# Loading and quantising the state-space weights in pieces, with the row statistics of X in the same stage

## The chip, the cores and the metric

The kernel runs on one core of one Trainium2 chip. The metric is the device time of one execution in microseconds (us); the time of a kernel is the median of several runs.

## What is computed

The reference is a two-layer decoder on 16 sequences of 128 tokens with 512 features. Each of its six sublayers has the form `x = x + f(layernorm(x))`: a state-space layer, a cross-attention, a mixture of experts, a gated self-attention, a latent attention and a feed-forward layer. Only the beginning of the first sublayer matters here. Its five weight matrices are quantised to 8 bits, each with one scale for the whole matrix, and so the largest magnitude of a whole matrix is needed before any element of it can be rounded:

```
def qw(w):
    s = jnp.max(jnp.abs(w)) / 127.0
    return (jnp.clip(jnp.round(w / s), -128.0, 127.0), s)
```

The matrices, as the kernel gets them (transposed on the host where that is needed), are `w_in` (512 x 2048), `w_conv` (1024 x 4), `w_xp` (1024 x 160), `w_dt` (128 x 1024) and `w_mout` (1024 x 512), all in 32-bit floats. The normalised input goes through `w_in`, a causal convolution with four taps, the projection `w_xp`, the projection `w_dt`, a scan over the time steps, and at last `w_mout`.

## The kernel before, in words

`build` runs eight stages one after the other: `stage_weights`, `stage_mamba` for each half of the 16 sequences, then one stage each for cross-attention, experts, self-attention, latent attention and the feed-forward layer. `Core.run` puts a barrier of all engines at the end of every stage, so no instruction of a stage starts before the last one of the stage ahead has ended, on whatever engine.

**`stage_weights`** prepares the five weights. 128 partitions hold the rows; `w_in` is stored as KD = 4 blocks of 2048 columns, 8192 columns in all, `w_out` as CD = 8 blocks of 512, 4096 in all. What each engine does, in the order in which its queue holds it:

- SyncE issues one DMA for each weight (lines 240 and 242) in the order `w_in`, `w_conv`, `w_xp`, `w_dt`, `w_out`, and then one for the first eight tiles of X (line 243). Each has a semaphore of its own.
- VectorE waits for one weight after the other and takes the largest magnitude of each partition, one instruction a weight (line 277). It fills in five constants (280), waits for GpSimd, makes the scales (282 to 285) and then rounds each weight to 8 bits, one instruction a weight (line 289). A tail of small instructions follows (291 to 304) that prepares A, the skip factor and two masks.
- GpSimd makes the identity matrices, waits for all five maxima and takes the largest over the partitions (line 270, `partition_all_reduce`).
- ScalarE loads small tensors through its own DMA queue, takes an exponential, and then casts each rounded weight to bf16 (line 257), one instruction a weight, each waiting for the rounding of the whole weight. TensorE does nothing in this stage.

**`stage_mamba`** begins, in both halves, with the layer norm of eight tiles of X, each 128 x 512. In half 0 SyncE also stores the bf16 `w_in` to memory (line 343). VectorE clears the pads of the convolution's input (349), runs `ln_stats_dve`, which takes the statistics of the eight tiles in a loop (`bn_stats`, line 176) and combines them in small instructions with two SBUF inputs and others, with a square root on ScalarE between them (line 202). Then VectorE rounds a tile (line 358), ScalarE casts it (397), TensorE transposes it (426) and VectorE copies the transposed tile out (364), in turn for eight tiles. Beside that, GpSimd builds the diagonal matrices of the convolution from `wq_cv`, eight instructions (line 387). TensorE starts the input projection (line 435) only after it has waited for all eight transposed tiles and for all eight of GpSimd's instructions:

```
pe.wait_ge(diag_ready, CD)
staggered(pe, CD, [(2, conv), (0, hs), (3, gate)])
```

From there the projection, the convolution (448), the activation and the roundings run as a pipeline over eight blocks of channels.

## Time and profile before

| what | value |
|---|---|
| median of 3 runs | 3713.24 us (3712.74 to 3714.73) |
| the profiled execution's own time | 3712.4 us |
| its span, first to last instruction | 3710.4 us |
| mean granted clock of TensorE | 0.920 |
| stage_weights, 0 to 49.15 us | VectorE busy 25.46 us, ScalarE 14.35 us, GpSimd 1.57 us, TensorE 0 |
| half 0 up to the end of its input projection, 49.15 to 116.5 us | TensorE busy 48.52 us, VectorE 40.18 us, ScalarE 33.25 us, GpSimd 9.30 us |
| the rest, 116.5 to 3710.4 us | the scan of half 0, half 1 and the other stages |

A line of the timeline gives the start and the duration in us, the engine (SPq is SyncE's queue), the line of the kernel, the operation and its tiles, and in brackets how long the engine was idle before it and what ended that. Names differ a little from the code: `w_q` is a rounded weight, `conv_diag` the diagonal matrices, `x` the rounded tile of X. PE is TensorE, DVE is VectorE, ACT is ScalarE, POOL is GpSimd.

### The profile page before, as it was taken

What the parts mean: (1) busy time and instruction counts of PE and PEld (TensorE: products, weight loads), DVE (VectorE), ACT (ScalarE), POOL (GpSimd) and SP (SyncE); (2) the same over time, 40 slices, a digit from 0 to 9 for tenths busy, and PEclk for the clock granted to TensorE, in tenths of its full rate; (3) what the DMA queues carried; (4) which work ended last, traced back from release to release, by engine and by line L of the source; (5) the groups of instructions that cost most, each with busy time, mean ns of one, the idle gap of its engine ahead of it and who ended that gap; (6) DMA issues with size and microseconds to landing.
All of it is one profiled execution on the core that took longest, in us unless ns stands there. A gap on an engine that the chain in (4) does not pass through costs nothing. (4 is left out here: it accounts for less than half of the span.)

```text
span 3710.4 us, 63952 instructions
## 1 busy us (share of the span) xinstructions
PE 3146.2 (85%) x17690; PEld 1932.6 (52%) x17690; DVE 2817.3 (76%) x4812; ACT 1583.9 (43%) x2879; POOL 1855.5 (50%) x1253
## 2 busy tenths in 40 slices
PE   2479976599889816569999999997999999969999
PEld 1168852488667614336656565663455555534444
DVE  5779976899777566277978788895888888884555
ACT  3667736677444313113333343443555545432111
POOL 1289951799701016343534334333878888750221
PEclk9689987799999757779999999998999999988999
DMA  3100011000010225311010100112111111110001
GB/s 128 46 1 1 0 46 46 1 1 0 27 48 20 105 85 190 69 56 41 0 40 0 40 0 26 50 20 59 38 34 37 34 36 35 28 40 26 25 25 45
DMA packets 143730, 143.50 MB, mean 39 GB/s; under 512 B 96510, under 2 KB 106222, under 8 KB 140818
## 3 DMA queue, kind: packets, MB, share of 16 engines
q1 hardware_dynamic: 138098, 133.71, 11.6%
q0 software_dynamic: 3920, 8.44, 1.2%
q8 instruction: 49, 0.80, 0.1%
q10 hardware_dynamic: 1616, 0.16, 0.0%
q14 instruction: 47, 0.39, 0.0%
HBM read 100.67 MB, written 20.64 MB: 33 GB/s over the span
## 5 line engine op out<-in xcount | busy, mean ns | idle before, releaser
L739 DVE TENSOR_TENSOR_SCAN X<-wq_in,pair 128x1024 f32<-128x1024 f32 x256 | 562.4, 2265 | 49.6 <-ACT wq_in L704 24.5
L781 POOL TENSOR_TENSOR X<-X,cbc 128x1024 f32<-128x1024 f32 x256 | 539.8, 2136 | 22.8 <-DVE X L739 20.0
L833 PE MATMUL pair<-X,ident_f 128*128 128x256 f32 x2048 | 486.7, 381 | 14.4 <-POOL X L781 14.4
L1092 PE MATMUL pair<-arena 128*128 (+2 forms) x1472 | 450.5, 324 | 15.6 <-DMA arena<-arena 3.5
L1093 PE MATMUL pair<-arena 128*128 (+2 forms) x1472 | 453.8, 324 | 0.0
L1094 PE MATMUL pair<-arena 128*128 (+2 forms) x1472 | 450.5, 324 | 0.0
L833 PEld LDWEIGHTS pair<-X,ident_f 128*128 128x128 f32 x2048 | 371.2, 191 | 65.0 <-POOL X L781 19.9
L704 ACT ACTIVATE wq_in<-dt,A 128x508 f32 (+1 forms) x512 | 325.2, 707 | 131.7 <-DVE X L739 131.5
L1922 POOL TENSOR_TENSOR arena<-arena,minus_half 128x5 f32<-128x5 f32 x64 | 103.2, 1613 | 482.7 <-DVE arena L2043 482.7
L1092 PE MATMUL pair<-arena,zh 128*128 (+2 forms) x768 | 268.1, 349 | 25.7 <-POOL arena L1796 23.4
L2452 POOL TENSOR_TENSOR arena<-arena 128x512 f32<-128x512 f32 x192 | 243.6, 1270 | 86.7 <-DVE arena L2482 86.6
L1093 PE MATMUL pair<-arena,zh 128*128 (+2 forms) x768 | 268.4, 350 | 0.0
L1094 PE MATMUL pair<-arena,zl 128*128 (+2 forms) x768 | 268.1, 349 | 0.0
L2482 DVE TENSOR_TENSOR arena<-pair,arena 128x512 f32<-128x512 f32 x384 | 251.0, 682 | 6.8 <-POOL arena L2458 2.3
L2458 POOL TENSOR_TENSOR arena<-arena 128x512 bf16<-128x512 f32 x192 | 220.1, 1159 | 50.0 <-ACT arena L2422 49.7
L1092 PEld LDWEIGHTS pair<-arena 128*128 128x128 bf16 (+1 forms) x1472 | 144.2, 98 | 136.9 <-issue 5.6
L1094 PEld LDWEIGHTS pair<-arena 128*128 128x128 bf16 (+1 forms) x1472 | 144.2, 98 | 113.7 <-issue 0.7
L1093 PEld LDWEIGHTS pair<-arena 128*128 128x128 bf16 (+1 forms) x1472 | 144.1, 98 | 111.0 <-issue 1.3
L2491 DVE SCALAR_TENSOR_TENSOR X<-pair,arena,X 128x512 f32 (+1 forms) x256 | 189.2, 742 | 1.0 <-PE pair L1094 1.0
L822 PE MATMUL pair<-b_diag,dtuT 128*128 128x256 bf16 x1024 | 156.8, 277 | 13.7 <-DVE X L739 11.4
L2422 ACT ACTIVATE arena<-arena 128x512 bf16<-128x512 f32 x192 | 120.4, 627 | 80.4 <-POOL arena L2452 80.3
L2616 POOL TENSOR_TENSOR ff_wh<-ff_wf,zero 128x1536 bf16<-128x1536 f32 x11 | 30.2, 2747 | 227.4 <-PE pair L1094 227.2
(394 smaller groups left out, 7221.7 us busy)
## 6 DMA issues: line engine op xcount, KB each, us to landing
arena<-in_w_qkv SPq DMA_DIRECT2D x4, 2560.0 KB, 8.9
ff_wf<-in_ff_w SPq DMA_DIRECT2D x11, 768.0 KB, 4.3
cbc<-c_rows SPq DMA_DIRECT2D x8, 1024.0 KB, 7.6
ex_wf<-in_ex_w SPq DMA_DIRECT2D x8, 1024.0 KB, 5.8
arena<-in_w_latent SPq DMA_DIRECT2D x16, 512.0 KB, 3.6
ex_kept<-kept_counts SPq DMA_DIRECT2D x7, 1024.0 KB, 9.2
expert_sums<-moe_zeros SPq DMA_DIRECT2D x1, 4864.0 KB, 14.7
w_in_f<-in_w_in SPq DMA_DIRECT2D x1, 4096.0 KB, 13.3
```

The source lines that it names most:

```text
L704: ins = act.activation(out[:, :, n, 1:], src[:, :, 1:], ACT.Exp, scale=col(at(c.A, i), nq * SN + n))
L739: dve.tensor_tensor_scan(hst[:, k % RING, :], a, PR[k % 2][:], 0.0, ALU.mult, ALU.add).then_inc(h_ready, 1)
L781: g.tensor_tensor(hst[:, k % RING, :], hst[:, k % RING, :], cbc[:, nq, b0 * SN * P:(b0 + 2) * SN * P], ALU.mult).then_inc(hc_ready, 1)
L822: ins = pe.matmul(out[:, :, hh * HP:(hh + 1) * HP], dtuT[:, s, (b0 + b) * 2 + hh, :], bdiag[:, b0 + b, hh, nq * SN:(nq + 1) * SN, :], star ...
L833: ins = pe.matmul(out, c.ident_f[:], src[:, :, n, :], start=False, stop=(nq == NST // SN - 1 and p == 1 and n == SN - 1))
L1092: pe.matmul(out, lh, rh, start=start, stop=False)
L1093: pe.matmul(out, lh, rl, start=False, stop=False)
L1094: return pe.matmul(out, ll, rh, start=False, stop=stop)
L2452: g.tensor_tensor(A[:, n, :], A[:, n, :], B[:, n, :], ALU.add).then_inc(y_ready, 1)
L2458: g.tensor_tensor(yl[:, s * NQC + n, :], A[:, n, :], yh[:, s * NQC + n, :], ALU.subtract).then_inc(yl_ready, 1)
L2482: ins = dve.tensor_tensor(rows(buf[:, chunk, :]), src, repeated(tab[:, which, chunk, :], 4), ALU.mult)
L2491: dve.scalar_tensor_tensor(xt, b_out[j % 2], at(rsum, i % 4)[:, j:j + 1], xt, ALU.mult, ALU.add).then_inc(x_done, 1)
```

## The change

The DMA of `w_in` becomes four, one for each block of 128 rows, each with its semaphore; that of `w_out` becomes two halves. The order of the DMAs becomes `w_in` (4), `w_out` (2), `w_xp`, `w_dt`, `w_conv`, X. The maxima of `w_in` and `w_out` are taken by pieces and brought together by two small instructions. The rounding and the cast of `w_in` go by four pieces; the other weights are rounded and cast whole. The statistics of X for half 0 move from `stage_mamba` into `stage_weights`, between the roundings and the tail, as eight instructions written out, and `ln_stats_dve` gets an argument to leave its loop out. Half 1, and the other users of `ln_stats_dve`, keep the loop.

```diff
--- before.py
+++ after.py
@@ -168,14 +168,13 @@
         self.sems = []
 
 
-def ln_stats_dve(dve, step, x, st, var, std_ready, var_ready, mean, rstd, tiles, n_ready, eps):
-
-
-    base = step.base + step.n
-    with dve.Fori(0, tiles) as t:
-        dve.bn_stats(st[:, bass.ds(t, 1), :].rearrange("p a b -> p (a b)"),
-                     x(t)).then_inc(step.sem, 1)
-    step.n += tiles
+def ln_stats_dve(dve, step, x, st, var, std_ready, var_ready, mean, rstd, tiles, n_ready, eps, stats_made=False):
+
+    if not stats_made:
+        with dve.Fori(0, tiles) as t:
+            dve.bn_stats(st[:, bass.ds(t, 1), :].rearrange("p a b -> p (a b)"),
+                         x(t)).then_inc(step.sem, 1)
+        step.n += tiles
     step.wait()
     ev, od = st[:, :, 0:3], st[:, :, 3:6]
     m2 = var[:, 0, :]
@@ -206,7 +205,10 @@
 
 
     nc = c.nc
-    ld_w = [c.sem(f"mw_{n}_loaded") for n in ("in", "conv", "x", "dt", "out")]
+    ld_in = [c.sem(f"mw_in{k}_loaded") for k in range(KD)]
+    ld_out = [c.sem(f"mw_out{k}_loaded") for k in range(2)]
+    ld_w = [c.sem(f"mw_{n}_loaded") for n in ("conv", "x", "dt")]
+    parts_ok, stats_ok = c.sem("absmax_parts_ready"), c.sem("row_stats_ready")
     ld_s, ld_x = c.sem("mw_small_loaded"), c.sem("x_loaded")
     ident0, ident_ok = c.sem("ident_zeroed"), c.sem("ident_ready")
     am_ok, amr_ok = c.sem("absmax_ready"), c.sem("absmax_all_ready")
@@ -221,6 +223,13 @@
         ws = [w_in, w_cv, w_xp, w_dt, w_out]
         q8 = [c.sb(f"w_q8_{i}", list(w.shape), I8, ctx=tmp) for i, w in enumerate(ws)]
         am = c.sb("absmax", [P, 5], ctx=tmp)
+        am_in, am_out = c.sb("absmax_in", [P, KD], ctx=tmp), c.sb("absmax_out", [P, 2], ctx=tmp)
+
+        def in_part(ap, k):
+            return ap[:, k * 2 * DIN:(k + 1) * 2 * DIN]
+
+        def out_part(ap, k):
+            return ap[:, k * (CD // 2) * D:(k + 1) * (CD // 2) * D]
         amr = c.sb("absmax_all", [P, 5], ctx=tmp)
         wsc = c.sb("w_scale", [P, 5], ctx=tmp)
         inv = c.sb("w_inv_scale", [P, 5], ctx=tmp)
@@ -231,15 +240,17 @@
         with nc.Block() as block:
             @block.sync
             def _(sp):
-                for i, (w, src) in enumerate(((w_in, d["w_in"].rearrange("(k p) n -> p k n", p=P)),
-                               (w_cv, d["w_conv"].rearrange("(k p) n -> p k n", p=P)),
-                               (w_xp, d["w_xp"].rearrange("(k p) n -> p k n", p=P)),
-                               (w_dt, d["w_dt"]),
-                               (w_out, d["w_mout"].rearrange("(k p) n -> p k n", p=P)))):
-                    if w is w_dt:
-                        sp.dma_start(w[:], src).then_inc(ld_w[i], 16)
-                    else:
-                        sp.dma_start(w[:].rearrange("p (k n) -> p k n", n=src.shape[2]), src).then_inc(ld_w[i], 16)
+                for k in range(KD):
+                    sp.dma_start(in_part(w_in, k), d["w_in"][k * P:(k + 1) * P]).then_inc(ld_in[k], 16)
+                rows = CD * P // 2
+                for k in range(2):
+                    sp.dma_start(out_part(w_out, k).rearrange("p (k n) -> p k n", n=D),
+                                 d["w_mout"][k * rows:(k + 1) * rows].rearrange("(k p) n -> p k n", p=P)).then_inc(ld_out[k], 16)
+                sp.dma_start(w_xp[:].rearrange("p (k n) -> p k n", n=XP),
+                             d["w_xp"].rearrange("(k p) n -> p k n", p=P)).then_inc(ld_w[1], 16)
+                sp.dma_start(w_dt[:], d["w_dt"]).then_inc(ld_w[2], 16)
+                sp.dma_start(w_cv[:].rearrange("p (k n) -> p k n", n=TAPS),
+                             d["w_conv"].rearrange("(k p) n -> p k n", p=P)).then_inc(ld_w[0], 16)
                 sp.dma_start(c.X[:, 0:HT, :], d["x"][0:HT].rearrange("b t d -> t b d")).then_inc(ld_x, 16)
                 sp.wait_ge(ld_x, 16)
 
@@ -252,8 +263,11 @@
                 act.dma_start(c.ssm_ln_w[:], d["ssm_ln_w"]).then_inc(ld_s, 16)
                 act.wait_ge(ld_s, 80)
                 act.activation(flat(c.A[:]), flat(c.A[:]), ACT.Exp).then_inc(a_ok, 1)
-                for i in range(5):
-                    act.wait_ge(q8_ok, i + 1)
+                for k in range(KD):
+                    act.wait_ge(q8_ok, k + 1)
+                    act.activation(in_part(outs[0], k), in_part(q8[0], k), ACT.Copy).then_inc(wb_ok, 1)
+                for i in range(1, 5):
+                    act.wait_ge(q8_ok, KD + i)
                     act.activation(outs[i], q8[i][:], ACT.Copy).then_inc(wb_ok, 1)
 
             @block.gpsimd
@@ -272,9 +286,20 @@
             @block.vector
             def _(dve):
                 step = Steps(dve, dstep)
-                for i, w in enumerate(ws):
-                    dve.wait_ge(ld_w[i], 16)
-                    dve.tensor_reduce(am[:, i:i + 1], w[:], AX.X, ALU.max,
+                for k in range(KD):
+                    dve.wait_ge(ld_in[k], 16)
+                    dve.tensor_reduce(am_in[:, k:k + 1], in_part(w_in, k), AX.X, ALU.max,
+                                      apply_absolute_value=True).then_inc(parts_ok, 1)
+                for k in range(2):
+                    dve.wait_ge(ld_out[k], 16)
+                    dve.tensor_reduce(am_out[:, k:k + 1], out_part(w_out, k), AX.X, ALU.max,
+                                      apply_absolute_value=True).then_inc(parts_ok, 1)
+                dve.wait_ge(parts_ok, KD + 2)
+                dve.tensor_reduce(am[:, 0:1], am_in[:], AX.X, ALU.max).then_inc(am_ok, 1)
+                dve.tensor_reduce(am[:, 4:5], am_out[:], AX.X, ALU.max).then_inc(am_ok, 1)
+                for i in (2, 3, 1):
+                    dve.wait_ge(ld_w[i - 1], 16)
+                    dve.tensor_reduce(am[:, i:i + 1], ws[i][:], AX.X, ALU.max,
                                       apply_absolute_value=True).then_inc(am_ok, 1)
                 for i in range(5):
                     step(dve.memset(c.mcoef[:, i:i + 1], unit[i]))
@@ -284,9 +309,13 @@
                 step(dve.reciprocal(inv[:], wsc[:]))
                 step(dve.tensor_tensor(c.mcoef[:], c.mcoef[:], wsc[:], ALU.mult))
                 step.wait()
-                for i, w in enumerate(ws):
-
-                    dve.tensor_scalar(q8[i][:], w[:], inv[:, i:i + 1], None, ALU.mult).then_inc(q8_ok, 1)
+                for k in range(KD):
+                    dve.tensor_scalar(in_part(q8[0], k), in_part(w_in, k), inv[:, 0:1], None, ALU.mult).then_inc(q8_ok, 1)
+                for i in range(1, 5):
+                    dve.tensor_scalar(q8[i][:], ws[i][:], inv[:, i:i + 1], None, ALU.mult).then_inc(q8_ok, 1)
+                dve.wait_ge(ld_x, 16)
+                for t in range(HT):
+                    dve.bn_stats(c.st[:, t, :], c.X[:, t, :]).then_inc(stats_ok, 1)
                 dve.wait_ge(a_ok, 1)
                 step(dve.tensor_scalar(flat(c.A[:]), flat(c.A[:]), -1.0, None, ALU.mult))
                 dve.wait_ge(ld_s, 80)
@@ -349,7 +378,7 @@
                 dve.memset(hsp[:, :, :, 0:TAPS - 1], 0.0).then_inc(steps, 1)
                 step.n += 1
                 ln_stats_dve(dve, step, lambda t: at(c.X, t + T0), c.st[:, 0:HT], c.var[:, :, 0:HT],
-                             std_ready, var_ready, c.mean[:, 0:HT], c.rstd[:, 0:HT], HT, 1, LN_EPS)
+                             std_ready, var_ready, c.mean[:, 0:HT], c.rstd[:, 0:HT], HT, 1, LN_EPS, stats_made=half == 0)
                 step(dve.tensor_scalar(c.rstd[:, 0:HT], c.rstd[:, 0:HT], 1.0 / S_IN, None, ALU.mult))
                 step.wait()
```

## Rows read from the trace of the kernel before

**Rows 1.** The page, busy time of each engine over the whole span.
```profile
PE 3146.2 (85%) x17690; PEld 1932.6 (52%) x17690; DVE 2817.3 (76%) x4812; ACT 1583.9 (43%) x2879; POOL 1855.5 (50%) x1253
```
**Rows 2.** DMA issues of 0 to 60 us: KB each, us from issue to landing.
```profile
w_out_f<-in_w_mout SPq DMA_DIRECT2D x1, 2048.0 KB, 10.3
X<-in_x SPq DMA_DIRECT2D x1, 2048.0 KB, 15.2
...
w_xp_f<-in_w_xp SPq DMA_DIRECT2D x1, 640.0 KB, 15.5
...
w_cv_f<-in_w_conv SPq DMA_DIRECT2D x1, 16.0 KB, 13.9
```
**Rows 3.** Timeline of stage_weights, SyncE's queue.
```profile
1.33 0.50 SPq L242 DMA_DIRECT2D w_cv_f<-in_w_conv  x1
...
1.87 8.58 SPq L242 DMA_DIRECT2D w_xp_f<-in_w_xp  x1
...
13.70 0.44 SPq L242 DMA_DIRECT2D w_out_f<-in_w_mout  x1
...
14.18 1.22 SPq L243 DMA_DIRECT2D X<-in_x  x1
```
**Rows 4.** Timeline of stage_weights, VectorE and ScalarE.
```profile
14.10 8.69 DVE L277 TENSOR_REDUCE absmax<-w_in_f 128x1 f32<-128x8192 f32 x1 [14.10 <-DMA w_in_f<-in_w_in]
...
22.80 1.48 DVE L277 TENSOR_REDUCE absmax<-w_xp_f 128x1 f32<-128x1280 f32 x1
24.19 1.21 DVE L277 TENSOR_REDUCE absmax<-w_dt_f 128x1 f32<-128x1024 f32 x1
25.31 4.41 DVE L277 TENSOR_REDUCE absmax<-w_out_f 128x1 f32<-128x4096 f32 x1
...
30.78 4.49 DVE L289 TENSOR_SCALAR w_q<-w_in_f,w_inv_scale 128x8192 int8<-128x8192 f32 x1
35.18 0.23 DVE L289 TENSOR_SCALAR w_q<-w_cv_f,w_inv_scale 128x32 int8<-128x32 f32 x1
35.30 7.03 ACT L257 ACTIVATE wq_in<-w_q 128x8192 bf16<-128x8192 int8 x1 [19.48 <-DVE w_q L289]
...
39.05 0.22 DVE L291 TENSOR_SCALAR A<-A 128x128 f32<-128x128 f32 x1
...
39.98 0.29 DVE L304 COPY half_sel<-ident_b 128x128 bf16<-128x128 bf16 x2
42.23 0.21 ACT L257 ACTIVATE wq_cv<-w_q 128x32 f32<-128x32 int8 x1
...
44.46 3.60 ACT L257 ACTIVATE wq_out<-w_q 128x4096 bf16<-128x4096 int8 x1
```
**Rows 5.** Timeline of the start of stage_mamba, half 0.
```profile
49.15 1.28 ACT L202 ACT_TABLE_LOAD   x1 [1.09 <-PEq L167]
...
49.53 4.84 DVE L176 BATCH_NORM_STATS2 ln_stats<-X  x8 [0.17 <-issue]
...
56.02 1.00 DVE L358 TENSOR_SCALAR x<-X,ln_mean,ln_rstd 128x512 int8<-128x512 f32 x2
...
56.62 9.30 POOL L387 TENSOR_TENSOR conv_diag<-ident_b,wq_cv 128x512 bf16<-128x512 bf16 x8 [26.35 <-issue]
...
68.11 3.59 PE L435 MATMUL pair<-xqT,wq_in 128*128 128x512 bf16 x8 [0.52 <-DVE xqT L364]
...
73.08 1.90 PE L435 MATMUL pair<-xqT,wq_in 128*128 128x512 bf16 x8 [1.38 <-DVE hs L371]
```
**Rows 6.** Line 387 by itself, GpSimd's queue: durations in ns, first and last start.
```profile
L387 POOLq MODIFY_POOL_CONFIG  x2: 11/11/11, 49.2 to 49.3; - x2
```
**Rows 7.** Timeline of the start of stage_mamba, half 1.
```profile
532.97 8.02 POOL L387 TENSOR_TENSOR conv_diag<-ident_b,wq_cv 128x512 bf16<-128x512 bf16 x8 [22.41 <-SPq L325]
...
542.29 1.00 DVE L358 TENSOR_SCALAR x<-X,ln_mean,ln_rstd 128x512 int8<-128x512 f32 x2
...
553.03 3.55 PE L435 MATMUL pair<-xqT,wq_in 128*128 128x512 bf16 x8 [0.52 <-DVE xqT L364]
```

## The prediction

> **What bounds the kernel now.** I read the page first, for the engines' shares: TensorE is busy 85% of the span, and VectorE and GpSimd have large shares too [rows 1]. That average says nothing about this change, which touches only the first 68 us, in most of which TensorE does nothing. What counts there is the order of the work, and since every stage ends in a barrier, a microsecond taken off the last engine of a stage comes off the whole time. So I read next, for the first 68 us, the DMA issues with their time to landing, SyncE's queue, and the timeline of VectorE, ScalarE and GpSimd.
>
> The DMAs land one after the other: w_conv at 1.33 + 13.9 = 15.2 us, w_xp at 1.87 + 15.5 = 17.4, w_out at 13.70 + 10.3 = 24.0, X at 14.18 + 15.2 = 29.4 [rows 2, 3]. X's 2048 KB took the 5.4 us between the last two, and w_out is as large, so w_dt had landed at 24.0 - 5.4 = 18.6. VectorE stood idle until w_in landed at 14.1, then took 8.69 us for its maximum and from there on was behind the DMAs: w_out was there at 24.0, its maximum began at 25.31 and ended at 29.7 [rows 4]. The scales were ready 1.06 us later, and rounding began at 30.78. ScalarE could cast w_in only when all of it was rounded, from 35.30, and its last cast ended at 44.46 + 3.60 = 48.06. That is the end of the stage; VectorE had been done at 40.27. The next stage began at 49.15, 1.09 us later. There 4.84 us of row statistics stood ahead of everything, the first tile was rounded at 56.02, and TensorE's projection began at 68.11, held by the eighth transposed tile [rows 5]. GpSimd's eight diagonal blocks began only at 56.62 and ended at 65.92: they were 2.2 us from being what TensorE waited for.
>
> **The change, part by part.**
>
> *Loads.* The bytes are the same, and so the last weight should land at 24.0 and X at 29.4 as before, only in another order. w_in's last piece lands at 14.1, w_out's halves (2.7 us each) at 16.8 and 19.5, w_xp (17.4 - 15.2 = 2.2) at 21.7, w_dt (1.2) at 22.9, w_conv (1.1) at 24.0. The four added DMAs cost about 0.5 us each on SyncE's queue, as w_conv's issue did [rows 3], beside the transfers. The 8.58 us that w_xp's issue took there is a wait for room; X's issue now stands behind w_conv's, and a stall there is a rival below.
>
> *Maxima.* Between the rows of 8192 and 4096 columns lies 1.045 us per 1000 columns with 0.13 fixed, so a piece of 2048 takes 2.27 [rows 4]. The pieces of w_in arrive about every 2.6 us, so three are hidden and the last ends at 16.4. w_out's second half goes from 19.5 to 21.8. The wait for the six pieces has the rest of VectorE's queue behind it, but falls on the engine's own work: I give it and the two joins 0.3 together, to 22.1. Then w_xp 1.4, w_dt 1.1, w_conv 0.2 (each start overlaps the end before by 0.09): 24.8 in place of 29.7. It can't be below 24.2, when w_conv has landed, nor above 29.7 unless the pieces bring nothing. GpSimd's part and the scales keep their 1.06: rounding begins at 25.8, **5.0 us** earlier.
>
> *Rounding and casts.* Three more instructions cost VectorE 3 x 0.12 (0.2 fixed, less the overlap). w_in takes 4.40 + 0.36, to 30.6, and the rest as between 35.18 and 39.05, to 34.4. ScalarE begins after the first piece, at 25.8 + 1.3 = 27.1, not after all of it: 3.2 us more. Its casts of 2048 columns take 1.79 from start to start (from 7.03 and 3.60), 7.2 for four, to 34.3; the other weights as before, 42.23 to 48.06, to 40.1 [rows 4].
>
> *Statistics.* Eight instructions at 4.84 / 8 = 0.6 us [rows 5] follow the roundings on VectorE: 34.4 to 39.2. X has then been there for 5 us, so the added wait is free; queued behind it is only the tail, 1.2 us (39.05 to 40.27), on which nothing but the barrier depends. VectorE ends at 40.4 and is now the last, 0.3 after ScalarE. So of 4.84 us nearly all lies beside the casts. The stage ends at 40.4 in place of 48.06, **7.7 us** less, and the next begins at 41.5.
>
> *What is late next.* Without the loop the first tile is rounded 4.9 us sooner against the stage's start. The square root needs ScalarE's table, loaded 1.28 us into the stage, about when the small combining instructions end, so this costs nothing. The eight tiles would be transposed 18.96 - 4.9 = 14.1 us after the stage's start. But TensorE also waits for GpSimd. In half 0 GpSimd reconfigured at 49.2 [rows 6] and started its first block only 7.47 us after the stage's start, with nothing named that held it; in half 1, with no such instruction, it started 0.02 us after ScalarE's first [rows 7]. I read that as a load of code after the `partition_all_reduce` of the stage before; it does not depend on VectorE, so it stays. The eight blocks took 9.30 us beside the roundings of X and 8.02 in half 1; half beside them, I take 9.0. With 0.1 for the semaphore TensorE starts 7.47 + 9.0 + 0.1 = 16.6 us into the stage instead of 18.96: **2.4 us** less, and the other 2.5 of the statistics are lost.
>
> The Trainium skill bears on this: GPSIMD Engine Reference, section Instruction dispatch, puts the first call after a `MODIFY_POOL_CONFIG` at about 6 us of loading that no instruction shows. By its 5.95 us the gain would be an estimated 1.5 us more; the trace's 7.4 decides.
>
> The first eight matmuls of the projection took 3.59 us and the next eight 1.90 [rows 5]. TensorE now stands 2 to 3 us idle ahead of them. If that leaves one more group at the slow pace, it costs 1.7 us; since half 1 shows the same 3.55 from its first group [rows 7], I take 0.
>
> **The sum.** 5.0 + 3.2 - 0.2 (more instructions) - 0.3 (VectorE last) = 7.7, and 2.4: 10.1 us off the profiled execution's 3712.4, so 3702.3. The median of the runs is 0.8 higher; from it, 3703.1.
>
> **The rivals.**
>
> *GpSimd does not hold TensorE.* Its late start came from something that moves along, such as the store of w_in, or is shorter. Then TensorE starts 14.1 us into the stage: 12.6 us gained, 3700.6. Against it: the reconfiguration stands exactly at the stage's start, and half 1 lacks both. Chance 0.09.
>
> *GpSimd starts at once.* That is worse. In half 1 it ran from the stage's start, VectorE's first tile was rounded 9.3 us after, when GpSimd was done, and TensorE started 20.1 us after it, although the statistics ended long before [rows 7]. Then the removed loop is worth nothing, TensorE starts 1.1 us later in its stage than before, and 6.6 us are left: 3706.6. The Trainium skill, SBUF — State Buffer, section Who interferes with whom, has the rule: a VectorE instruction with two SBUF inputs contends with GpSimd's reads, one with a single input does not by itself. Rows 7 agree by their 9.3. Chance 0.05, as nothing removes the reconfiguration.
>
> *The pieces do not do what they say.* If the four transfers of w_in share the DMA engines and all land near 14.1, VectorE has the same 15.6 us of maxima ahead of it and 0.3 more. Rounding starts at 31.1, and only the casts and the statistics gain: the stage is 2.4 us shorter, with 2.4 after it 4.8, or 3708.4. For it speaks that one transfer runs on all DMA engines; against it, that the DMAs of before landed strictly in order [rows 2, 3]. Chance 0.11.
>
> *Slower.* SyncE's issue of a load of 1024 rows once took 8.58 us [rows 3]. If w_xp, w_dt, w_conv and X each stall that long, from 3.6 on, X's issue ends at 37.9 and it lands 15.2 later, at 53.1. VectorE's statistics and its tail wait there; the stage ends at 59.1, 11 us later than before, and with the 2.4 the kernel takes 3721.9. It costs from a landing of X at 34.4 on, and outweighs the gain from 44.5 on. Against it: only w_xp's issue was so long, and X's took 1.22. Chance 0.05.
>
> **How the numbers follow.** The forecast has 0.70. A measurement of this kernel can tell about 0.2%, 7.4 us, from no change, so faster means below 3705.8. The forecast is there but for 0.02 (the slow group, with a stall of some us), and so is the first rival: 0.77. Within 0.2% are the second and third rivals and those 0.02: 0.18. Slower: 0.05. The range goes down to 3699, below the first rival by the spread of the runs, and up to 3708, the second with one slow group. It leaves out the slower case, most of the third and a little of the tails.
>
> **What would show it.** In the profile after: a w_in piece's maximum starting well before 14.1; rounding from about 25.8; ScalarE's first cast near 27.1; the statistics at 34.4 with no wait for X; the second stage from 41.5; GpSimd's first block 7.5 us after it; TensorE's projection from about 58.1, with GpSimd named as what ended its wait. From 116.5 - 10 us on the traces should agree. I am wrong if rounding starts after 28, if X is waited for, if TensorE waits for the eighth tile, or if the difference changes after the projection, for then something other than the order of this work is in play.

## The result, and the profile after

The changed kernel takes 3703.34 us (median of 10 runs, 3701.76 to 3705.54) against 3713.33 for the kernel before (10 runs, 3711.98 to 3717.04). The ratio is 0.9973, with a 95% interval of 0.9963 to 0.9982: 10.0 us, or 0.27%, faster. The prediction had 3703.1. The profiled execution took 3703.79 us, with a span of 3701.8, which is only 8.6 less than the 3710.4 of before. Where the other 1.4 us went turns out to matter below.

The timeline of the weights stage, SyncE's queue, VectorE and ScalarE, of the changed kernel:

```profile
6.34 2.29 DVE L291 TENSOR_REDUCE absmax_in<-w_in_f 128x1 f32<-128x2048 f32 x1 [6.34 <-DMA w_in_f<-in_w_in]
8.97 2.29 DVE L291 TENSOR_REDUCE absmax_in<-w_in_f 128x1 f32<-128x2048 f32 x1 [0.35 <-DMA w_in_f<-in_w_in]
...
11.53 2.29 DVE L291 TENSOR_REDUCE absmax_in<-w_in_f 128x1 f32<-128x2048 f32 x1 [0.27 <-DMA w_in_f<-in_w_in]
14.12 2.29 DVE L291 TENSOR_REDUCE absmax_in<-w_in_f 128x1 f32<-128x2048 f32 x1 [0.31 <-DMA w_in_f<-in_w_in]
...
16.59 3.88 SPq L254 DMA_DIRECT2D X<-in_x  x1
17.14 2.29 DVE L295 TENSOR_REDUCE absmax_out<-w_out_f 128x1 f32<-128x2048 f32 x1 [0.73 <-DMA w_out_f<-in_w_mout]
...
20.22 2.29 DVE L295 TENSOR_REDUCE absmax_out<-w_out_f 128x1 f32<-128x2048 f32 x1 [0.80 <-DMA w_out_f<-in_w_mout]
...
26.42 4.87 DVE L313 TENSOR_SCALAR w_q<-w_in_f,w_inv_scale 128x2048 int8<-128x2048 f32 x4
27.74 7.31 ACT L268 ACTIVATE wq_in<-w_q 128x2048 bf16<-128x2048 int8 x4 [8.00 <-DVE w_q L313]
...
35.08 4.84 DVE L318 BATCH_NORM_STATS2 ln_stats<-X 128x6 f32<-128x512 f32 x8
...
37.18 3.60 ACT L271 ACTIVATE wq_out<-w_q 128x4096 bf16<-128x4096 int8 x1
...
40.75 0.29 DVE L333 COPY half_sel<-ident_b 128x128 bf16<-128x128 bf16 x2
```

These answer to [rows 3, 4]. The maxima of w_in's pieces start at 6.34, 8.97, 11.53 and 14.12, each when its piece lands (the bracket names the DMA), so the DMAs do land one after the other. The two halves of w_out are there at 17.14 and 20.22. Rounding starts at 26.42 in place of 30.78, ScalarE's first cast at 27.74 in place of 35.30, and the statistics follow the roundings at 35.08 with no idle time before them: X had landed at 16.59 + 13.0 = 29.6.

The DMA issues of the same kernel in its first 52 us (KB each, us to landing), which answer to [rows 2]:

```profile
w_in_f<-in_w_in SPq DMA_DIRECT2D x4, 1024.0 KB, 8.7
w_out_f<-in_w_mout SPq DMA_DIRECT2D x2, 1024.0 KB, 15.0
X<-in_x SPq DMA_DIRECT2D x1, 2048.0 KB, 13.0
...
ssm_ln_w<-in_ssm_ln_w ACTq DMA_DIRECT2D x1, 80.0 KB, 16.4
```

The timeline of the start of half 0, and after it line 416, the old 387, by itself, which answer to [rows 5, 6]:

```profile
42.19 1.28 ACT L201 ACT_TABLE_LOAD   x1 [1.41 <-PEq L167]
...
44.17 1.00 DVE L387 TENSOR_SCALAR x<-X,ln_mean,ln_rstd 128x512 int8<-128x512 f32 x2
...
49.17 8.69 POOL L416 TENSOR_TENSOR conv_diag<-ident_b,wq_cv 128x512 bf16<-128x512 bf16 x8 [23.25 <-issue]
...
58.00 3.57 PE L464 MATMUL pair<-xqT,wq_in 128*128 128x512 bf16 x8 [2.71 <-POOL conv_diag L416]
...
62.95 3.59 PE L464 MATMUL pair<-xqT,wq_in 128*128 128x512 bf16 x8 [1.38 <-DVE hs L400]
```

```profile
L416 POOLq MODIFY_POOL_CONFIG  x2: 11/11/11, 42.3 to 42.3; - x2
```

The stage begins at 42.19 in place of 49.15, and TensorE's projection at 58.00 in place of 68.11: 10.1 us sooner, as forecast. What ended TensorE's wait is now named as GpSimd's diagonal blocks, where it was the eighth transposed tile. One thing came otherwise than forecast: the second group of eight matmuls took 3.59 us like the first, where it had taken 1.90 in [rows 5]. The projection of the next step of the half (x times w_xp, line 597 before, 626 after) began at 116.50 before and at 108.06 here: of 10.1 us, 8.4 were left. The prediction had named a change of the difference after the projection as a sign that something other than the order of this work is in play, and that sign is here.

To compare the experiments I use three moments of each trace: the start of the state-space stage (ScalarE's table load), the start of the projection, and the start of that next step. They carry the change's effect without what the rest of the kernel adds.

| kernel | rounding starts | stage starts | projection starts | second group, us | next step starts | median of runs |
|---|---|---|---|---|---|---|
| before | 30.78 | 49.15 | 68.11 | 1.90 | 116.50 | 3713.33 |
| changed | 26.42 | 42.19 | 58.00 | 3.59 | 108.06 | 3703.34 |
| e5, control | 26.95 | 42.72 | 58.53 | 3.29 | 108.29 | 3704.14 |
| e12, control | 27.05 | 42.82 | 58.64 | 1.90 | 106.90 | 3704.05 |

### The profile page after: what moved, and what is told of

It is laid out like the page before. It is cut to its first block and busy times, and to the rows that moved or that the text cites. A ratio compares the mean times of both kernels' runs of the same rounds, so it can differ in the third digit from the quotient of the medians.

```text
span 3701.8 us, 63691 instructions
## 1 busy us (share of the span) xinstructions
PE 3131.7 (85%) x17446; PEld 1932.9 (52%) x17690; DVE 2818.8 (76%) x4821; ACT 1584.1 (43%) x2882; POOL 1855.0 (50%) x1253
## 5 line engine op out<-in xcount | busy, mean ns | idle before, releaser
L1122 PE MATMUL pair<-arena 128*128 (+2 forms) x1469 | 452.6, 324 | 4.8
L1123 PE MATMUL pair<-arena 128*128 (+2 forms) x1470 | 449.6, 324 | 0.2
L1121 PE MATMUL pair<-arena 128*128 128x512 bf16 (+2 forms) x1382 | 419.4, 320 | 16.3 <-DVE X L2520 3.6
L1121 PE MATMUL pair<-arena,zh 128*128 (+2 forms) x738 | 257.0, 348 | 27.9 <-POOL arena L1825 24.1
L1122 PE MATMUL pair<-arena,zh 128*128 (+2 forms) x766 | 267.7, 349 | 1.6
```

The lines of the kernel that those rows point to most:

```text
L1121: pe.matmul(out, lh, rh, start=start, stop=False)
L1122: pe.matmul(out, lh, rl, start=False, stop=False)
L1123: return pe.matmul(out, ll, rh, start=False, stop=stop)
```

## The experiments

They were run in three sets, each on one chip with the kernel before beside it; its medians were 3714.5 (e1 to e4), 3714.37 (e5 to e8) and 3713.7 (e9 to e12). The second and the third set have the changed kernel in them too (e5 and e12, the controls). The first set has not: its medians are read by their distance from the kernel before, which is 10.0 us for the changed kernel.

### e1 and e11: TensorE's wait for GpSimd put where its data is used

```diff
                 def conv(i, s):
+                    if isinstance(i, int) and i == 0:
+                        pe.wait_ge(diag_ready, CD)
                     pe.wait_ge(hsp_ready, i + 1)
...
-                pe.wait_ge(diag_ready, CD)
                 staggered(pe, CD, [(2, conv), (0, hs), (3, gate)])
```

> The changed kernel, but TensorE waits for GpSimd's eight diagonal blocks ahead of the first convolution, and not ahead of the projection. Theory (GpSimd holds TensorE from 55.3 to 58.0 us, and the idle stretch costs a second slow group of eight matmuls): the projection starts at about 55.4, its first eight matmuls take 3.6 us and the next eight 1.9, GpSimd's blocks are done (57.9) before the first convolution wants them, and the next stage of the half (line 626 in the changed kernel, 108.06 there) starts 2.6 + 1.7 = 4.3 us sooner, near 103.8; the kernel takes about 3699. Rival (the slow pace ends at a fixed moment near 66 us, whatever TensorE did before): the second group and the first convolution are slow too, and of the 2.6 us nothing is left: 107 to 108, 3702 to 3703. Rival (GpSimd is not what holds TensorE): the projection starts at 58.0 as before.

> The kernel of e1 again, beside a control on the same chip. Theory: the next stage of the half starts at 103.9 to 104.4 us as in e1, 3.8 to 4.2 before the control's; of that, 2 to 4 us are left at the end, since the later stages differed by up to 3.3 us between kernels in which nothing of theirs was changed: 1 to 4 us less than the control's median. Rival (what is gained here is all given back at the later rises of TensorE's clock): the control's median.

The timeline of TensorE and GpSimd in e1:

```profile
49.96 8.64 POOL L416 TENSOR_TENSOR conv_diag<-ident_b,wq_cv 128x512 bf16<-128x512 bf16 x8 [23.91 <-SPq L354]
...
55.56 0.13 PEld L464 LDWEIGHTS pair<-xqT,wq_in 128*128 128x128 bf16 x2 [0.78 <-DVE xqT L393]
...
60.44 1.90 PE L464 MATMUL pair<-xqT,wq_in 128*128 128x512 bf16 x8 [1.38 <-DVE hs L400]
...
62.17 1.91 PE L479 MATMUL pair<-hsp,conv_diag 128*128 128x512 bf16 x8
...
103.86 3.62 PE L627 MATMUL pair<-wq_xp,u 128*128 128x160 bf16 x32 [1.65 <-PEq L354]
```

The projection started at 55.56, held by the eighth tile again, so GpSimd was what held it in the changed kernel, and the first convolution found the blocks done soon enough (58.60, against a start at 62.17). The second group was fast, and the next step began at 103.86, as expected. The repeat, e11, had the projection at 55.85 and a slow second group, here from its timeline:

```profile
60.83 3.59 PE L464 MATMUL pair<-xqT,wq_in 128*128 128x512 bf16 x8 [1.38 <-DVE hs L400]
```

Its next step began at 105.94, though TensorE had stood idle for only 0.5 us. The rival of the fixed moment falls as well, since the fast pace came at 60.4 or before in e1 and near 64 in e11. The medians are 3702.12 in e1, where 3699 had been expected, and 3701.37 in e11; the control beside e11 has 3704.05. They lie 12.4 and 12.3 us under the kernel before beside them, where the changed kernel lies 10.0 under its own: a gain of about 2.4, near the 2.4 to 2.8 us by which the projection starts earlier, and without the 1.7 us of a second group. e11 is 2.7 us under its control; its ratio to the kernel before is 0.9967 (0.9955 to 0.9979), an interval that overlaps that of the changed kernel.

### e2: TensorE kept busy ahead of the projection

```diff
+                for _ in range(6):
+                    pe.matmul(PR[3][:, 0:512], c.wq_in[:, 0, 0:P], xqT[:, 0, 0:512], start=True, stop=True)
                 pe.wait_ge(diag_ready, CD)
```

> The changed kernel with six matmuls of 512 columns (about 2.6 us) into an unused bank ahead of TensorE's wait for GpSimd, so that TensorE is busy where it stood idle. The projection must start at 58.0 as in the changed kernel. Theory (idle time ahead of the projection makes more of it run at the slow pace): the first or at least the second group of eight takes 1.9 us in place of 3.6, and the next stage of the half starts 1.7 to 3.4 us sooner than 108.06; the kernel takes 3700 to 3701.7. Rival (the moment decides, not TensorE's past): both groups take 3.6 us and the kernel takes 3703.3.

The six matmuls ran from 56.02 and the projection from 58.56. Its first group took 3.11 us and its second 1.90, and the next step began at 106.47. That is what the theory of idle time asks for, but e12 shows the same second group with nothing in the idle time, so the profile does not decide it. The median speaks against the theory: 3704.59, where 3700 to 3701.7 had been expected, is 9.9 us under the kernel before, and the changed kernel without the six matmuls is 10.0 under. Nor did the projection start where it does without them: the six, at the slow pace, held it until 16.2 us after the stage's start in place of 15.8.

### e3 and e4: the statistics left where they were, and the statistics moved alone

e3 is the changed kernel with `stats_made` never set and this taken out; e4 is the kernel before with this put in, and the loop left out in half 0:

```diff
                 dve.wait_ge(ld_x, 16)
                 for t in range(HT):
                     dve.bn_stats(c.st[:, t, :], c.X[:, t, :]).then_inc(stats_ok, 1)
```

> The changed kernel with the row statistics of X left in the state-space stage, so that only the loads, maxima, rounding and casts by pieces are new. Theory: VectorE ends about 36.2, ScalarE's casts end the stage at 40.8, the next begins at about 41.9, TensorE's projection starts 18.9 later at 60.8, held by the eighth transposed tile, with only one slow group; the next stage of the half starts at 109.2, 1.2 us later than in the changed kernel: the kernel takes about 3704.5. By that the moved statistics bring 1.2 us of their 4.84. Rival (the statistics bring the 3 us by which TensorE started earlier against its stage): 3706.5, with the projection starting at 61 and two slow groups, so the next stage at 111.

> The kernel before with nothing changed but the row statistics of X, moved to VectorE behind the roundings of the weights stage. Theory: the stage still ends with ScalarE's casts at 48.06, since VectorE ends near 45.1; GpSimd's first block starts 7.0 to 7.5 us after the next stage's start and TensorE's projection 15.8 to 16.6 after it, at 65.0 to 65.7, with two slow groups; the next stage of the half starts at 115.1 to 115.8 in place of 116.50: 0.7 to 1.4 us gained, 3712 to 3712.6. Rival (no second slow group): 2.4 to 3.1 us gained. Rival (GpSimd does not hold TensorE): 4.9 gained.

The stage's start, the statistics and the projection in the timeline of e3, and then of e4:

```profile
41.96 1.28 ACT L201 ACT_TABLE_LOAD   x1 [1.13 <-PEq L167]
...
42.35 4.84 DVE L175 BATCH_NORM_STATS2 ln_stats<-X  x8 [0.17 <-issue]
...
61.08 3.59 PE L461 MATMUL pair<-xqT,wq_in 128*128 128x512 bf16 x8 [0.52 <-DVE xqT L390]
```

```profile
38.93 4.84 DVE L292 BATCH_NORM_STATS2 ln_stats<-X 128x6 f32<-128x512 f32 x8
...
49.03 1.28 ACT L201 ACT_TABLE_LOAD   x1 [1.09 <-PEq L167]
...
64.85 3.57 PE L438 MATMUL pair<-xqT,wq_in 128*128 128x512 bf16 x8 [2.71 <-POOL conv_diag L390]
```

e3's stage began at 41.96 and its projection at 61.08, 3.1 us later than in the changed kernel. Its median is 3706.91, 7.6 under the kernel before on that chip. e4's stage began at 49.03, practically as before: the statistics, at 38.93, lay wholly beside the casts. Its projection, at 64.85, started 3.3 us sooner than before, and its median, 3711.01, is 3.5 lower, though its interval (0.9983 to 1.0001) does not exclude no change. So at the projection the moved statistics bring 3.1 to 3.3 us of their 4.84 from either side, and the rest of the change 7.0; the two medians agree within their spread. The expectations charged the statistics with a second slow group and so put them at about 1 us. In these profiles it was so, e3 with a fast second group and its next step at 109.47, e4 with a slow one (3.59) and at 114.92; the medians do not show it.

### e5 and e12: the changed kernel again

> The changed kernel itself, as the measure for the others of this chip. All theories: the next stage of the half starts at 108.1 us, and the time is 10 us (0.27%) under the kernel before, give or take 1.

> The changed kernel itself again, as the control of this chip: next stage of the half at 108.1 to 108.3 us. If the second group of eight matmuls is at the slow pace by the chance of the moment and not by TensorE's idle 2.7 us (e8 had the idle time and only one slow group), this execution may as well show 106.4 to 106.6.

TensorE's first groups in e12:

```profile
58.64 3.46 PE L464 MATMUL pair<-xqT,wq_in 128*128 128x512 bf16 x8 [2.71 <-POOL conv_diag L416]
...
63.48 1.90 PE L464 MATMUL pair<-xqT,wq_in 128*128 128x512 bf16 x8 [1.38 <-DVE hs L400]
```

It is the same kernel as the changed one, with the same 2.7 us idle and GpSimd named as its end, and the second group took 1.90 us. e12's next step began at 106.90, where the changed kernel's was at 108.06 with its projection 0.64 us sooner. So the slow second group comes and goes between executions of one kernel, and the 1.7 us of the first profile are not a fixed cost of the change. That the change has no part in it is not shown. These are all fourteen profiles, each one execution:

| TensorE ahead of the projection | second group, us |
|---|---|
| idle 2.7 us, held by GpSimd | changed 3.59, e5 3.29, e12 1.90, e4 3.59, e8 1.90, e9 3.59, e10 3.48 |
| idle 0.5 us, held by the eighth tile | before 1.90, e1 1.90, e11 3.59, e3 1.90, e6 1.90, e7 1.90 |
| busy with the six matmuls | e2 1.90 |

The slow group stands in five of seven with the longer idle time and in one of six with the shorter. That is a leaning, with too few executions to prove it. The medians show no charge for it: 10.0, 10.2 and 9.7 us (changed, e5, e12), for projections 10.1, 9.6 and 9.5 sooner. But what such a leaning would cost, about 1 us, is less than they can tell.

### e6 and e7: what delays GpSimd

```diff
                 g.partition_all_reduce(amr[:], am[:], P, ABSMAX).then_inc(amr_ok, 1)
+                g.tensor_tensor(warm[:], c.mhalf[:], c.mhalf[:], ALU.mult)
```

e7 has this and, ahead of the diagonal blocks, `g.wait_ge(xq8_ready, 1)`.

> The changed kernel with one small two-input instruction on GpSimd behind the partition_all_reduce of the weights stage, so that what delayed its first diagonal block is over when the state-space stage begins. Theory (GpSimd's 7 us are a load that follows the change of configuration, and VectorE's instructions with two SBUF inputs wait for GpSimd's): the first block starts within 0.1 us of the stage's start, VectorE's small combining instructions wait for about one block each, the first tile is rounded 6 to 7 us after the stage's start in place of 2.0, TensorE's projection starts at 59 to 60 in place of 58.0 but with one slow group, and the next stage of the half starts at 107.5 to 108.5. Harder form of the theory (nothing of VectorE's gets through before the last block): first tile at 51.5, projection at 62.3, next stage at 110.6. Rival (the 7 us have another cause, such as the store of w_in): the first block starts at about 49.2 as before.

> As the one before, and GpSimd's first block waits for VectorE's first rounded tile, so that the blocks do not meet the small combining instructions. Theory: the first block starts at about 44.8 and the last ends near 54; the eight tiles, rounded beside the blocks, take the 12 us that they took in the kernel before, so the projection starts at about 56.2, held by the eighth tile and no more by GpSimd, with one slow group; the next stage of the half starts at 104.5 us, 3.6 sooner than in the changed kernel. Rival (the second slow group does not hang on TensorE's idle time): 106.2.

GpSimd and VectorE in the timeline of e6:

```profile
25.70 0.41 POOL L285 PARTITION_ALL_REDUCE absmax_all<-absmax  x1 [23.42 <-DVE absmax L304]
...
33.39 2.03 POOL L286 TENSOR_TENSOR pool_warm<-minus_half 128x8 f32<-128x8 f32 x1 [7.28 <-issue]
...
42.41 8.22 POOL L418 TENSOR_TENSOR conv_diag<-ident_b,wq_cv 128x512 bf16<-128x512 bf16 x8 [6.99 <-POOLq L167]
...
42.63 0.85 DVE L184 TENSOR_TENSOR ln_var<-ln_stats 128x8 f32<-128x8 f32 x1
43.40 0.16 DVE L185 TENSOR_TENSOR ln_var<-ln_stats 128x8 f32<-128x8 f32 x1
43.49 1.01 DVE L186 TENSOR_TENSOR ln_var<-ln_stats 128x8 f32<-128x8 f32 x1
44.53 0.96 DVE L188 TENSOR_SCALAR ln_mean<-ln_var 128x8 f32<-128x8 f32 x1
...
45.49 1.01 DVE L190 TENSOR_SCALAR ln_var<-ln_var 128x8 f32<-128x8 f32 x1
...
48.52 2.40 DVE L389 TENSOR_SCALAR x<-X,ln_mean,ln_rstd 128x512 int8<-128x512 f32 x2
```

The small added instruction (line 286) stood idle for 7.28 us after the `partition_all_reduce`, with no DMA of w_in's store anywhere near, and the diagonal blocks then started 0.02 us after the stage. The delay belongs to the first ordinary instruction after the `partition_all_reduce`; it moved with it. Between 6.9 and 7.6 us passed from the stage's start to the first block in all twelve profiles without that instruction. The Trainium skill, GPSIMD Engine Reference, section Instruction dispatch, puts about 6 us of code loading on the first call to a freshly loaded GpSimd kernel, counted from the `MODIFY_POOL_CONFIG`. The runs agree with such a cost, at about 7 us here; that code is what takes the time, no run shows.

The first tile's rounding began at 48.52, 6.1 us after the stage's start, and the projection at 59.85, 1.3 later than in the control of the set (next step at 108.21, median 3704.92). Starting GpSimd early is no gain, as the second rival said, although milder: five of VectorE's small instructions took 0.85 to 1.01 us in place of 0.17, about one block each (8.22 / 8 = 1.03), and none stood for all eight. Half 1 of the kernel before shows the same, and the second rival could have been priced from it: the statistics ran beside the blocks there at full speed (4.85 us, to 538.16), and then three instructions were drawn out. The first and the last of them in its timeline:

```profile
538.19 0.83 DVE L185 TENSOR_TENSOR ln_var<-ln_stats 128x8 f32<-128x8 f32 x1
...
539.94 1.07 DVE L187 TENSOR_TENSOR ln_var<-ln_stats 128x8 f32<-128x8 f32 x1
```

The first tile's 9.3 us in [rows 7] were thus 5.2 to the end of the statistics and some 3 in these instructions, not a wait until GpSimd was done. In e6 the drawn-out ones were not only those with two inputs: line 188 (0.96 us) and line 190 (1.01) have one, and took 0.17 in the changed kernel. So my reading of the rule was too narrow. The same section of the Trainium skill, SBUF — State Buffer, Who interferes with whom, also names `tensor_scalar` among the operations that can take the shared pair.

In e7 the blocks ran from 45.33 for 8.98 us and the eighth tile held the projection, at 57.22, 1.0 later than expected, since roundings beside blocks took 0.92 to 1.42 us. The next step began at 105.11, 3.2 sooner than in the control; 1.3 of that is the earlier projection and the rest a faster pace of the first two groups (3.09 and 1.90 against 3.57 and 3.29), which comes and goes. The median is 3701.95, 2.2 under the control's and 12.4 under the kernel before: as much as moving TensorE's wait, and as there GpSimd no longer holds the projection.

### e8: w_in rounded and cast as a whole

```diff
-                for k in range(KD):
-                    act.wait_ge(q8_ok, k + 1)
-                    act.activation(in_part(outs[0], k), in_part(q8[0], k), ACT.Copy).then_inc(wb_ok, 1)
-                for i in range(1, 5):
-                    act.wait_ge(q8_ok, KD + i)
+                for i in range(5):
+                    act.wait_ge(q8_ok, i + 1)
                     act.activation(outs[i], q8[i][:], ACT.Copy).then_inc(wb_ok, 1)
```

with VectorE's roundings whole in the same way.

> The changed kernel with w_in rounded and cast as a whole again; loads and maxima by pieces as in the changed kernel. Theory: rounding starts at 26.4, ScalarE's first cast at 30.9, its last ends at 43.7 and so the stage, the next one begins at 44.8 in place of 42.2, all after it as in the changed kernel: the next stage of the half starts at 110.7, 2.6 us later. Rival (VectorE, with the statistics, is what ends the stage, so the casts are hidden): no change, 108.1.

```profile
26.32 4.49 DVE L310 TENSOR_SCALAR w_q<-w_in_f,w_inv_scale 128x8192 int8<-128x8192 f32 x1
...
30.84 7.03 ACT L268 ACTIVATE wq_in<-w_q 128x8192 bf16<-128x8192 int8 x1 [11.20 <-DVE w_q L310]
```

These lines of its timeline show the cast starting when all of w_in is rounded, 4.52 us after the rounding began, where it is 1.32 in the changed kernel. The stage began at 44.74 and the projection at 60.56, 2.6 us later than in the changed kernel and 2.0 later than in the control, whose rounding began 0.6 later. The next step, at 108.93, missed the expected 110.7, because this execution too had a fast second group. The median is 3707.68, 3.5 over the control's. From the start of rounding to the next stage e8 took 18.4 us and the control 15.8: the pieces of rounding and cast are worth these 2.6 us. The median's other 0.9 is within the spread of the runs.

### e9 and e10: the old order of the loads, and w_in in one

e9 has the DMAs and maxima of `w_conv`, `w_xp` and `w_dt` ahead of those of w_out's halves again. e10:

```diff
-                for k in range(KD):
-                    sp.dma_start(in_part(w_in, k), d["w_in"][k * P:(k + 1) * P]).then_inc(ld_in[k], 16)
+                sp.dma_start(w_in[:].rearrange("p (k n) -> p k n", n=2 * DIN), d["w_in"].rearrange("(k p) n -> p k n", p=P)).then_inc(ld_in[0], 16)
...
-                for k in range(KD):
-                    dve.wait_ge(ld_in[k], 16)
-                    dve.tensor_reduce(am_in[:, k:k + 1], in_part(w_in, k), AX.X, ALU.max,
+                dve.wait_ge(ld_in[0], 16)
+                dve.tensor_reduce(am_in[:, 0:1], w_in[:], AX.X, ALU.max,
```

> The changed kernel with the DMAs and the maxima in the order of the kernel before (w_in in its four pieces, w_conv, w_xp, w_dt, w_out in its two halves), so that w_out comes last. Theory (the DMAs land in the order in which they are issued, and what VectorE has to do behind the last large load is what counts): w_out's second half lands near 24, its maximum ends near 26.4, rounding starts at 27.6 to 27.9 in place of 26.4 to 26.9, the state-space stage begins 1.1 us later than in the control, and TensorE's projection too, near 59.4. Rival (only the pieces matter): no change.

> The changed kernel with w_in loaded by one DMA and its maximum taken by one instruction; order of the loads, halves of w_out, rounding and casts by pieces as in the changed kernel. Theory: the maximum of w_in runs from 14.1 to 22.8, all maxima end near 30, rounding starts at 31.0 as in the kernel before in place of 26.4 to 26.9, and the state-space stage begins 4.3 us later than in the control, near 46.8; the projection starts near 62.6. Rival (the new order of the loads is what brings the 4.4 us): rounding starts at 26.5 to 28.

The maxima and the start of rounding in the timeline of e10:

```profile
14.31 8.69 DVE L289 TENSOR_REDUCE absmax_in<-w_in_f 128x1 f32<-128x8192 f32 x1 [14.31 <-DMA w_in_f<-in_w_in]
...
22.91 4.47 DVE L293 TENSOR_REDUCE absmax_out<-w_out_f 128x1 f32<-128x2048 f32 x2
...
31.30 4.87 DVE L311 TENSOR_SCALAR w_q<-w_in_f,w_inv_scale 128x2048 int8<-128x2048 f32 x4
```

In one piece, w_in's maximum runs from 14.31 to 23.0 and everything waits behind it. Rounding starts at 31.30 and the stage at 47.07, 4.25 us after the control's 42.82, and the median, 3709.38, is 5.3 over the control's 3704.05. In e9 w_out's second half was there at 24.23 and rounding started at 27.82; the stage began at 43.59, 0.8 us after the control's (1.1 had been expected), and the median is 3705.54, 1.5 over. So of the 4.4 us by which rounding starts earlier, the pieces of w_in are the most, and the order brings 0.8. What the halves of w_out bring by themselves was not tried.

## Why the prediction was right, and where its steps were off

- *Loads and maxima.* 5.0 us were forecast for the start of rounding; it was 4.4 (30.78 to 26.42). The strict order of the DMAs held, and w_in's pieces came as computed. The mis-sized term is w_out: its halves took 3.0 and 3.1 us and not 2.7 each. In that stretch a small load of ScalarE's queue, `ssm_ln_w`, landed too, at 2.98 + 16.4 = 19.4. It is likely, though not tested, that those loads took the time.
- *Rounding and casts.* 3.2 us forecast for the earlier first cast, less 0.2 for more instructions. ScalarE's start moved by 7.56 us, 4.36 of it from the rounding's start, so 3.2; e8 shows that it comes from the pieces.
- *Stage's end.* 7.7 us forecast, 7.0 measured, off by the maxima's 0.6 and by a barrier that opened 1.15 us after VectorE's last instruction in place of 1.09. VectorE was the last engine, by 0.3, as forecast.
- *Statistics.* Removed from the path 4.9 us, and 2.5 of them lost to GpSimd was the forecast; 1.8 were lost (15.8 us from the stage's start to the projection, from 18.96). That GpSimd holds the projection is shown by e1, what the statistics bring by e3 and e4, and that GpSimd's delay is paid at its first ordinary instruction by e6. Two sizes were off: the first block came 6.98 us into the stage and not 7.47, which differs by that much between executions, and the eight took 8.69 and not 9.0.
- *The second slow group* was given a price of 1.7 us and taken as 0. Of three profiled executions of the kernel two paid it (3.59 and 3.29) and one did not (1.90). As a forecast of the first trace the step missed. For the median the 0 fits, but the runs do not show that it is right. The reason given, half 1's single slow group, was a weak one: its projection is held by the eighth tile after 0.52 us of idle time [rows 7], not by GpSimd.
- *The sum.* 10.1 us were forecast for the kernel, and so for the projection's start, and 10.1 found, but as 7.0 + 3.1 and not 7.7 + 2.4. Over its whole span the profiled execution is only 8.6 us shorter, since it paid for the slow group. That two errors of 0.7 us cancelled is luck, and so is part of how close the median came (3703.34 against 3703.1), for its runs spread over 3.8 us.
- *After the projection* I said that the traces should agree, and in the changed kernel they do: from the next step on its span has 3593.7 us and the kernel before 3593.9. Between the projection and that step they do not: 1.7 us of slow pace lie there. Nor does the agreement behind it hold for every execution: e1, e2 and e3 have 3597.0, 3596.5 and 3597.2, and so has e5, the changed kernel itself (3597.2). The last section has what is known of that.
- *The rivals.* GpSimd not holding TensorE and the pieces landing together are refuted by the profile. SyncE's queue did stall (w_xp's issue took 5.18 us, w_dt's 6.32 and X's 3.88), but no load was late by it: X landed at 29.6, where 29.4 had been computed. The second rival was right that an early GpSimd costs VectorE its start (e6), but too harsh: the projection began 17.5 us into the stage and not 20.1, since VectorE is held for a block at a time and not until the last.

## What to carry to other kernels

A load that an engine must read through before anything else can start is worth splitting so far that only the last piece's reading is left after the last byte; put a large one last only if nothing has to be read behind it. Work taken off the path at a stage's start brings only what the next wait there allows, so name that wait first: here it was GpSimd's first instruction after a `partition_all_reduce`, and moving TensorE's wait to the first use of its data brought another 2.4 us or so. When the expected gain is a few microseconds, compare the moments in the trace next to the change, and profile the same kernel more than once before a difference of two or three microseconds is explained.

## What the runs showed of the hardware

The moment at which TensorE goes from the slow pace to the fast one is not fixed by the kernel. Eight matmuls took 3.6 us or 1.9; in three executions of the changed kernel the second group took 3.59, 3.29 and 1.90, and in two of e1's kernel 1.90 and 3.59. The profile's granted clock reads 1.00 there in either case, so only the durations tell the pace. Further on the granted clock does show it. These are windows of 5 us at the start of the cross-attention stage: in the changed kernel, where the stage's first GpSimd instruction is at 1008.8; in e5, the same kernel, where it is at 1008.7; and in e1, where it is at 1004.7 (the columns are busy time and count of PE, PEld, DVE, ACT and POOL, then the granted clock, the DMA share and GB/s):

```profile
1018.80:1023.80 5.00, 2.17 (x6) 1.29 (x7) 2.06 (x10) 1.93 (x3) 0.00 (x0) 0.50 0.30 54
1023.80:1028.80 5.00, 4.88 (x16) 2.20 (x14) 3.87 (x6) 2.39 (x5) 0.00 (x0) 0.83 0.00 0
1028.80:1033.80 5.00, 4.94 (x34) 3.97 (x35) 4.93 (x10) 2.43 (x4) 0.00 (x0) 1.00 0.19 52
```

```profile
1023.70:1028.70 5.00, 5.00 (x10) 2.32 (x9) 2.77 (x4) 2.09 (x4) 0.00 (x0) 0.50 0.00 0
1028.70:1033.70 5.00, 5.00 (x34) 3.69 (x32) 4.57 (x8) 2.93 (x5) 0.00 (x0) 0.98 0.19 48
```

```profile
1019.70:1024.70 5.00, 5.00 (x10) 2.24 (x9) 2.77 (x4) 2.01 (x4) 0.00 (x0) 0.50 0.00 0
1024.70:1029.70 5.00, 5.00 (x34) 3.77 (x33) 4.66 (x8) 2.93 (x5) 0.00 (x0) 0.99 0.20 52
```

In all three the clock had fallen to 0.50, the level of 1.2 GHz, in the first 10 us of the stage, in which TensorE had nothing to do. It came back to 1.00, 2.4 GHz, in the window from 1023.8 in the changed kernel (0.83 in the mean), and only in the one from 1028.7 in e5 (0.98), though the stage had started at the same time. So e5 did more of this stage's work at the low clock, and its stage took 230.8 us in place of 229.3. In e1 the clock came back in the window from 1024.7 (0.99), and its stage took 230.7.

It would be easy to read e1's 1.4 us as a part of its lead that is given back, since its stage started 4.1 us sooner. But e5 lost as much with no lead, and e11, e1's kernel again, started the stage at 1006.6, 2.2 us ahead, and took 229.4. So this loss goes with the execution and not with the kernel. The same holds between the starts of the next two stages: 375.7 us in the changed kernel, 378.6 in e5, 378.0 in e1 and 375.9 in e11, with a mean granted clock of 0.72 in this stretch in the changed kernel and in e1. Which of its waits takes the time was not separated, and what decides the moment of a rise is left open.

From the start of the next step of half 0 to the end, nine of the fourteen profiles took 3593.3 to 3594.4 us and five (e1, e2, e3, e5 and e10) 3596.5 to 3597.2. That difference of some 3 us is as large as most of the effects looked for here, and so the spans of two single profiles, 3700.9 in e1 and 3701.8 in the changed kernel, say little about the two kernels.
